# Adapter keys with streaming weights, two early x tiles at the start of attention, and identity matmuls ahead of the first transposes

## What was changed

Three parts. The identity is now loaded from ScalarE's queue behind x, instead of from the sync engine's queue behind the first weights, and 14 matmuls of the identity with itself run ahead of the first transposes. In the last block of the first feed-forward the first two transposes of attention's x come ahead of gate tile 10; their `cut_hi` follows on ScalarE behind silu 10, as soon as slice k of the up product has passed (`s_passed`), their `cut_lo` on VectorE ahead of truncation 9, and the statistics and normalisations of that x come one tile earlier. The first two q and k products swap banks and wait for the products of the last two up tiles. The adapter's keys are computed like its values, with the adapter (80 columns) stationary and 512 columns of key weights moving, masked, and turned by 4 transposes (`akT`).

```diff
@@ the inner stage on PE @@
-    def inner_pe(self, pe, b):
+    def inner_pe(self, pe, b, early=0):
         for j in range(NJ):
+            if j == NJ - 1:
+                for k in range(early):
+                    self.transpose_x(pe, b + 1, k)
             self.gate(pe, b, j)
-            self.up(pe, b, j)
+            self.up(pe, b, j, early if j == NJ - 1 else 0)
@@ half_tile, on PE @@
             mm = pe.matmul(out, lo, xT[:, HI, k, :], start=False, stop=(k == NK - 1))
+            if k < passed:
+                mm.then_inc(self.s_passed, 1)
@@ inner_act @@
+            if j == NJ - 1:
+                for k in range(early):
+                    act.wait_ge(self.s_passed, k + 1)
+                    self.cut_hi(act, b + 1, k)
             if j:
                 self.cast_inner(act, b, j - 1)
@@ inner_dve @@
             self.multiply_inner(dve, b, j)
+            if j == NJ - 2:
+                for k in range(early):
+                    self.cut_lo(dve, b + 1, k)
             if last or j < NJ - 1:
                 self.truncate_inner(dve, b, j)
@@ the last block of the first feed-forward @@
-        f1.inner_pe(pe, NB - 1)
+        f1.inner_pe(pe, NB - 1, 2)
-        f1.inner_act(act, NB - 1, cut_qkv, False)
+        f1.inner_act(act, NB - 1, cut_qkv, False, 2)
-        f1.inner_dve(dve, NB - 1, 1, True, False)
+        f1.inner_dve(dve, NB - 1, 0, True, False, 2)
@@ opening @@
-        ("constants",), ("fx", 0), ("fx", 1), ("lastsign",), ("qk", 0, 0, 0), ("fx", 2), ("fx", 3), ("cut_aw",), ("qk", 0, 0, 1),
+        ("constants",), ("lastsign",), ("qk", 0, 0, 0), ("fx", 2), ("fx", 3), ("cut_aw",), ("qk", 0, 0, 1),
@@ bank_of @@
-        return SPARE + step[2]
+        return SPARE + 1 - step[2]
@@ qk, on PE @@
                     take_long(b, "qk", c, which)
+                    if b == 0 and c == 0:
+                        pe.wait_ge(f1.s_prod, NB * NJ - 1 + which)
@@ the load of the identity, and PE's first work @@
-        sp.dma_start(ident[:, :], ident_dram).then_inc(s_ident, 16)
+        act.dma_start(ident[:, :], ident_dram).then_inc(s_ident, 16)
         pe.wait_ge(s_ident, 16)
+        for _ in range(WARM_UP):
+            pe.matmul(ps[:, GATE, 0:P], ident[:, :], ident[:, :], start=True, stop=True)
         f1.transpose_first(pe)
@@ adapter keys, on PE @@
                 pe.wait_ge(s_aw_lo, 1)
+                for k in range(NK):
+                    mm = three(out[0:8 * NA, :], lambda part: aw[:, part, k, :],
+                               lambda part: w[:, part, k, C:2 * C], k == 0, k == NK - 1)
+                mm.then_inc(s_ak_mm, 1)
+            if kind == "akT":
+                out = take_short(step)
+                pe.wait_ge(*short_read(b, "ak"))
                 for c in range(NK):
-                    for k in range(NK):
-                        mm = three(out[:, c * NA:(c + 1) * NA], lambda part: w[:, part, k, C + c * P:C + (c + 1) * P],
-                                   lambda part: aw[:, part, k, 0:NA], k == 0, k == NK - 1)
+                    mm = pe.transpose(out[:, c * 8 * NA:(c + 1) * 8 * NA], a_T[:, c * P:(c + 1) * P], ident[0:8 * NA, 0:8 * NA])
                 mm.then_inc(s_ak_mm, 1)
@@ adapter keys, on VectorE @@
-                adapter_keys().then_inc(s_short, 1)
+                dve.wait_ge(s_ak_mm, 1)
+                dve.tensor_tensor(a_T[:, :].rearrange("p (c d) -> p c d", c=NK), short[0:8 * NA, :].rearrange("p (c d) -> p c d", c=NK),
+                                  ak_mask[:, :].rearrange("p (o d) -> p o d", o=1).broadcast_to([8 * NA, NK, P]),
+                                  ALU.mult).then_inc(s_short, 1)
+            if kind == "akT":
+                flat = ak_full[:, :, :].rearrange("p h a -> p (h a)")
+                dve.wait_ge(s_ak_mm, 2)
+                dve.tensor_copy(flat, short[:, 0:NK * 8 * NA]).then_inc(s_short, 1)
                 dve.wait_ge(*short_read(*step))
-                cut_adapter_keys()
+                cut_adapter_keys(flat)
```

More of the change, by code:

```diff
@@ L161, in __init__ @@
              ("rsum", [P, NT, GH], F32), ("a_sum", [P, NT * 8], F32)])
-        (self.staging,), (self.aw, self.raw_aw, self.ak_rest, self.av_mask, self.ak_mask, self.gate) = space(
+        (self.staging,), (self.aw, self.raw_aw, self.av_mask, self.ak_mask, self.gate) = space(
             "staging", 6 * C,
             [("raw", [P, 6 * C], F32)],
-            [("aw", [P, 2, NK, 8 * NA], F32R), ("raw_aw", [P, NK, 8 * NA], F32), ("ak_rest", [P, NK * 8 * NA], F32),
-             ("av_mask", [8 * NA, P], F32), ("ak_mask", [P, 8], F32), ("gating", [P, 1], F32)])
+            [("aw", [P, 2, NK, 8 * NA], F32R), ("raw_aw", [P, NK, 8 * NA], F32),
+             ("av_mask", [8 * NA, P], F32), ("ak_mask", [8 * NA, P], F32), ("gating", [P, 1], F32)])
         (self.w_dn,), (self.w_proj, self.yT, self.v, self.o_cols, self.parts_late, self.top, self.top_neg,
@@ L199 @@
 EARLY_TILES = 6
+WARM_UP = 14
 CUT_QKV = 5, 6, 8, 9
@@ L227, in __init__ @@
             sem, ("gu_hi", "gate_lo", "up_lo", "dn_hi", "dn_lo"))
-        self.s_lo = sem("xT_lo")
+        self.s_lo, self.s_passed = sem("xT_lo"), sem("xT_passed")
         self.s_gate, self.s_up, self.s_silu, self.s_prod = map(sem, ("gate", "up", "silu_done", "product"))
@@ L325, in transpose_first, with half_tile @@
                     last.then_inc(sh.s_tr, 1)
-    def half_tile(self, pe, b, j, which, bank, free, done, cut):
+    def half_tile(self, pe, b, j, which, bank, free, done, cut, passed=0):
         xT = self.sh.xT
@@ L344, in gate, with up @@
         self.half_tile(pe, b, j, 0, GATE + j % 2, self.s_silu, self.s_gate, self.s_gate_lo)
-    def up(self, pe, b, j):
-        self.half_tile(pe, b, j, 1, self.up_bank(b, j), self.s_prod, self.s_up, self.s_up_lo)
+    def up(self, pe, b, j, passed=0):
+        self.half_tile(pe, b, j, 1, self.up_bank(b, j), self.s_prod, self.s_up, self.s_up_lo, passed)
     def down(self, pe, b, t, first, inner=range(NJ)):
@@ L501, in outer_pe, with inner_act @@
                 self.down(pe, b, t, first)
-    def inner_act(self, act, b, between=None, last=True):
+    def inner_act(self, act, b, between=None, last=True, early=0):
         for j in range(NJ):
@@ L522, in outer_act, with inner_dve @@
         self.scale(act, b, NT - 1)
-    def inner_dve(self, dve, b, start, ahead, last=True):
+    def inner_dve(self, dve, b, start, ahead, last=True, early=0):
         for j in range(NJ):
             self.multiply_inner(dve, b, j)
+            if j == NJ - 2:
+                for k in range(early):
+                    self.cut_lo(dve, b + 1, k)
             if last or j < NJ - 1:
@@ L635 @@
              ("proj", 0): 1, ("proj", 1): 0, ("proj", 2): 1, ("proj", 3): 0}
-SHORT = ("xt", "ak", "av", "ascore", "amix", "aout", "mrow", "oT", "yt")
-SET_UP = ("constants", "lastsign", "lasttrunc", "lastcast", "cut_aw", "ones", "masks", "ak", "av")
+SHORT = ("xt", "ak", "akT", "av", "ascore", "amix", "aout", "mrow", "oT", "yt")
+SET_UP = ("constants", "lastsign", "lasttrunc", "lastcast", "cut_aw", "ones", "masks", "ak", "akT", "av")
 BEFORE_FIRST = ("load", "stats", "rstd", "normal", "xt", "xlo")
@@ L670, in opening @@
         ("turn", 1, 1, 0), ("turn", 1, 1, 1), ("turn", 1, 1, 2), ("fdown", 2), ("fout", 2), ("fdown", 3), ("fout", 3),
-        ("qk", 2, 0, 0), ("av",), ("qk", 2, 0, 1), ("masks",), ("qk", 2, 0, 2), ("qk", 2, 0, 3), ("sum", 1, 1), ("ak",),
+        ("qk", 2, 0, 0), ("av",), ("qk", 2, 0, 1), ("masks",), ("qk", 2, 0, 2), ("qk", 2, 0, 3), ("sum", 1, 1), ("ak",), ("akT",),
         ("fstore", 3), ("max", 0, 0), ("max", 0, 1), ("ascore", 0), ("max", 0, 2), ("max", 0, 3), ("max", 0, 4), ("max", 0, 5),
@@ L761, in run_phases @@
     aw, ak, av, a_T, a_prob, a_max, a_sum = sh.aw, sh.ak, sh.av, sh.a_T, sh.a_prob, sh.a_max, sh.a_sum
-    raw_aw, ak_rest, ak_mask, av_mask = sh.raw_aw, sh.ak_rest, sh.ak_mask, sh.av_mask
+    raw_aw, ak_mask, av_mask = sh.raw_aw, sh.ak_mask, sh.av_mask
+    ak_rest = raw_aw[:, :, :].rearrange("p k a -> p (k a)")
     ident_b, gate, late = sh.ident_b, sh.gate, sh.late
@@ L1016, in _ @@
                 out = take_short(step)
+                pe.wait_ge(s_aw_lo, 1)
                 for k in range(NK):
@@ L1397, in _, with cut_adapter_keys @@
     def _(dve):
[L1398 to L1409, removed]
+        def cut_adapter_keys(flat):
             def ak_part(i):
@@ L1415, in cut_adapter_keys @@
             dve.wait_ge(s_ak, 1)
-            dve.tensor_tensor(ak_rest[:, :], flat, ak_part(0), ALU.subtract).then_inc(s_ak, 1)
+            dve.tensor_tensor(ak_rest, flat, ak_part(0), ALU.subtract).then_inc(s_ak, 1)
             dve.wait_ge(s_ak, 2)
-            dve.tensor_copy(ak_part(1), ak_rest[:, :]).then_inc(s_ak, 1)
+            dve.tensor_copy(ak_part(1), ak_rest).then_inc(s_ak, 1)
             dve.wait_ge(s_ak, 3)
-            dve.tensor_tensor(ak_part(2), ak_rest[:, :], ak_part(1), ALU.subtract).then_inc(s_ak, 1)
```

(3 more changed lines are left out.)

## What the kernel has to compute

```python
def ffn(x):   # x: layer norm of the input, 512 wide; inner width 1376
    xf = x / 128
    inter = silu(xf @ w_gate.T) * (xf @ w_up.T)
    inter_q = trunc(clip(inter * 128, -128, 127))
    return trunc(clip(inter_q @ w_down.T * 128, -128, 127))

def attn(x):  # 32 heads of 16, causal; x of 4 x 512 x 512
    q, k, v = split(x @ w_attn.T)            # rope on q and k
    y = softmax(mask(q @ k.T / sqrt(16))) @ v
    _, ak, av = split(adapter_wte @ w_attn.T)     # adapter_wte is 10 x 512
    y = y + gating * softmax(q @ ak.T / sqrt(512)) @ av
    return y @ w_proj.T

x = x + 0.5 * ffn(layernorm(x))
x = x + attn(layernorm(x))
x = x + 0.5 * ffn(layernorm(x))
```

## Baseline

| | |
|---|---|
| median of 3 runs | 1232.75 us (1229.92 to 1236.91) |
| the profiled execution's own time | 1229.71 us |
| its span | 1228.0 us |
| busy, share of the span | PE 96%, PEld 70%, DVE 66%, ACT 49%, POOL 29% |
| chain that ended last | PE 88%, DVE 5%, ACT 3%, issue 2% |
| granted TensorE clock, mean | 0.987 |

### Profiler output for the unedited kernel

One profiled execution on the slowest core, in us unless ns is written; L12 is line 12 of the kernel. 1 busy time (PEld: TensorE's weight loads), 2 busy tenths in 40 slices (PEclk: granted clock), 3 DMA queues, 4 the chain that ended last, 5 costly groups with the idle time before them and its releaser, 6 DMA issues.

```text
span 1228.0 us, 20047 instructions
## 1 busy us (share of the span) xinstructions
PE 1176.1 (96%) x6780; PEld 857.3 (70%) x6780; DVE 810.6 (66%) x2088; ACT 598.0 (49%) x1031; POOL 356.2 (29%) x490
## 2 busy tenths in 40 slices
PE   6999999999898999999999999998899999999997
PEld 5878888888776555556655665554578788888886
DVE  5765655656756887788778877886545555565544
ACT  4533333323522676766676667675754333333332
POOL 5710000002331356644554455356335000000000
PEclk9999999999996999999999999999999999999999
DMA  6502011031021212222212221235033210200101
GB/s 210 164 26 86 1 44 60 0 141 56 16 95 39 90 61 75 72 80 81 83 64 84 81 85 58 89 115 167 28 104 105 69 60 1 102 0 17 52 1 52
DMA packets 55198, 86.42 MB, mean 70 GB/s; under 512 B 6660, under 2 KB 27780, under 8 KB 55108
## 3 DMA queue, kind: packets, MB, share of 16 engines
q1 hardware_dynamic: 54819, 84.76, 20.4%
q10 hardware_dynamic: 288, 0.52, 0.1%
HBM read 47.12 MB, written 12.58 MB: 49 GB/s over the span
## 4 chain that ended last, share of the span: by engine, by line
PE 88%; DVE 5%; ACT 3%; issue 2%; POOL 1%; DMA 1%; ACTq 0%; DVEq 0%; POOLq 0%
PE all_ps L365 13%; PE all_ps L338 12%; PE all_ps L340 12%; PE all_ps L339 12%; PE all_ps L1123 6%; PE all_ps L1108 6%; PE all_ps L1083 5%; PE all_ps L952 5%; PE all_ps L953 5%; PE all_ps L954 5%; PE all_ps L1131 1%; PE all_ps L1069 1%; PE all_ps L1051 1%; PE all_ps L314 1%; DVE small_prod L454 1%
## 5 line engine op out<-in xcount | busy, mean ns | idle before, releaser
L1509 DVE CUSTOM_DVE_ANT_0 all_ps<-all_ps,outer_parts_late 128x384 f32<-128x384 f32 (+3 forms) x512 | 241.8, 512 | 65.5 <-PE all_ps L1083 63.9
L338 PE MATMUL all_ps<-all_xT,weights_gate_up 128*128 128x512 f32 (+1 forms) x704 | 275.2, 391 | 1.0 <-DVE all_xT L434 1.0
L340 PE MATMUL all_ps<-all_xT,weights_gate_up 128*128 128x512 f32 (+1 forms) x704 | 274.4, 390 | 0.0
L339 PE MATMUL all_ps<-all_xT,weights_gate_up 128*128 128x512 f32 (+1 forms) x704 | 274.3, 390 | 0.0
L1297 ACT ACTIVATE inner_probs<-all_ps 128x512 f32<-128x512 f32 (+1 forms) x352 | 189.1, 558 | 116.4 <-PE all_ps L1108 112.3
L365 PE MATMUL all_ps<-outer_down,inner_inter 128*128 128x512 f32 (+1 forms) x704 | 167.4, 394 | 0.3 <-ACT small_sign L410 0.3
L454 DVE SCALAR_TENSOR_TENSOR small_prod<-small_sign,small_prod 128x512 f32<-128x512 bf16 (+1 forms) x120 | 91.9, 766 | 102.2 <-ACT small_sign L397 63.2
L338 PEld LDWEIGHTS all_ps<-all_xT,weights_gate_up 128*128 128x128 f32 (+1 forms) x704 | 130.5, 185 | 31.2 <-issue 2.3
L340 PEld LDWEIGHTS all_ps<-all_xT,weights_gate_up 128*128 128x128 f32 (+1 forms) x704 | 130.5, 185 | 29.5
L339 PEld LDWEIGHTS all_ps<-all_xT,weights_gate_up 128*128 128x128 f32 (+1 forms) x704 | 130.5, 185 | 29.4
L365 PEld LDWEIGHTS all_ps<-outer_down,inner_inter 128*128 128x128 f32 (+1 forms) x704 | 130.5, 188 | 27.2 <-ACT small_sign L410 0.5
(11 more groups left out here) (134 smaller groups left out, 1752.3 us busy)
## 6 DMA issues: line engine op xcount, KB each, us to landing
weights_stacks<-weights_parts SPq DMA_DIRECT2D x384, 64.0 KB
staging_raw<-in_w_gate_up SPq DMA_DIRECT2D x17, 512.0 KB, 3.6
h<-all_res SPq DMA_DIRECT2D x32, 256.0 KB, 2.1
all_xa<-h SPq DMA_DIRECT2D x8, 1024.0 KB, 5.7
all_res<-h SPq DMA_DIRECT2D x32, 256.0 KB, 2.7
staging_raw<-in_w_downT SPq DMA_DIRECT2D x20, 256.0 KB, 2.8
all_res<-in_x SPq DMA_DIRECT2D x16, 256.0 KB, 3.6
out_y<-all_res SPq DMA_DIRECT2D x16, 256.0 KB, 2.1
```

Source lines behind the costliest of these rows:

```text
L338: pe.matmul(out, hi, xT[:, HI, k, :], start=(k == 0), stop=False)
L339: pe.matmul(out, hi, xT[:, LO, k, :], start=False, stop=False)
L340: mm = pe.matmul(out, lo, xT[:, HI, k, :], start=False, stop=(k == NK - 1))
L1509: ins = dve.tensor_tensor_reduce(scores, scores, late[:, T - m:T], 1.0, -3e38, ALU.add, ALU.max, top[:, g % 2, t, h:h + 1])
```

## Timing with the edit

The edit hardly moved the run time (-0.48%).

The changed kernel takes 1226.92 us (median of 9 runs, 1224.91 to 1230.32) against 1232.63 us for the kernel before (9 runs, 1229.92 to 1236.91). The ratio is 0.9952, with a 95% interval of 0.9935 to 0.9968: about 5.9 us less, somewhere between 3.9 and 8.0.

What follows compares the result with a forecast made beforehand. TensorE was taken to bound the kernel, with 88% of the chain of waits. Savings of 1.5 + 2.7 + 4.6 + 0.5 = 9.3 us off 1232.75 us gave 1223.5 us, range 1217 to 1230.

Steps and rivals of the forecast that it cites:

- the streaming form of the adapter's keys: Adapter's keys: 8.76 us falls to 4.2 us, with a mask wait and 4 transposes added, so 4.6 us less.
- the early slices: Seam: TensorE runs straight into the first q product, saving 2.7 of the 5 us that idle time and slow clock cost.
- Slice 2: First q product at the seam: part of the idle time moves ahead of this slice, starting about 328.5 us, before 330.67.
- The step that failed: Start: if identity matmuls bring the clock up in time, 16 transposes save 0.09 us each, about 1.5 us.
- The half microsecond for a better clock behind the keys: Scores behind the adapter's keys: the clock doesn't fall as far, about 0.5 us more saved.
- the likeliest outcome named: Whole kernel: faster by over 0.5%, chance 0.74; within 0.5% had 0.22.
- The way to the other side: Seam: early cuts delay the third slice, half clock over 32 q and k matmuls costs 6.4 us, about 1239; slower by over 0.5%: 0.04.

## Looking back

### Why the prediction came out as it did

**The main cause** of the 5.9 us, by the trace and by the size measured alone, is the streaming form of the adapter's keys. It cut the stretch from the first key matmul to the first unit of scores from 8.76 to 4.25 us, and put alone into the kernel before it gave a ratio of 0.9962 (0.9942 to 0.9981), 4.7 us. The whole change without it gave 0.9971 (0.9957 to 0.9985) against 0.9952 with it, a step of only about 2.3 us. Each of these times is uncertain by about 2 us, so the times alone don't rank this cause above the second; the trace does. The step was forecast at 4.6 us and the trace shows 4.5. Its terms came out: twelve streaming matmuls, a wait of 0.94 us for the mask, four transposes. What it didn't say is where the time came from. The old form issued 48 matmuls of 10 columns, 0.11 us apart until the clock fell to its half level within the stretch and 0.21 us apart behind that. At the full clock they would have taken some 5.3 us, so most of the 4.5 us is half clock that the new form escaped: its stretch took 4.22 to 4.25 us in four profiles, all at the full clock, the old one 6.4 to 9.5 us in six. The size thus hung on the one trace of before: against the profile of before with 6.9 us the same step wins only 2.6 us.

**The second cause** is the early slices: alone they gave 0.9966 (0.9948 to 0.9984), 4.2 us. Two transposes of attention's x and their cuts come before the last tile, so that TensorE need not wait at the seam. They were forecast at 2.7 us. The mechanism was seen rightly, idle time that moves ahead of slice 2 (the third of four slices of x in the first product). Slice 2 was put at 328.5 us and came at 329.07; less the 0.9 us by which this trace started later, that is 328.2, so this step was right. What missed is the half clock behind it, which the 2.7 us needed to be gone. It lasted from about 329.5 to 333 us, and the 18 matmuls from slice 2 to the outer stage took 5.8 us, 4.5 in the kernel before. So the seam itself won 1.2 us in the trace. With the early slices alone, in a profile without that half clock, the seam was 2.7 us shorter than in the trace of before on record (317.2 against 319.9 us), as forecast. What still held slice 2 is the order on VectorE: with the early cuts put behind the truncation of tile 9, the wait ahead of slice 2 fell from 2.01 to 0.51 us and slice 2 came 0.8 us earlier. The outer stage came 2.4 us earlier there, as that profile had no half clock at the seam; but neither had one of the four profiles with the wait of 2.01 us, so the half clock is not shown to follow from the order. That the runs give these slices more than the seam shows was not forecast, and its cause stays open.

**The step that failed** is the one on the start: "if the identity matmuls bring the clock up in time ... about 1.5 us goes". They do bring it up, and the transposes took 1.91 us instead of 3.54. But the forecast never asked when the identity lands and how long 14 of these matmuls take. It lands at 7.82 us, they take 5.41 us (4.85 to 6.20 in four profiles), and the transposes start at 13.07 instead of 10.75 us. The first product matmul came 0.9 us later, not 1.5 us earlier: 2.4 us of the miss. Without the matmuls it came at 15.30 us, as before. Alone, with the moved load, they gave 0.9997 (0.9979 to 1.0014). That they don't cost more over many runs has a likely reason, which was argued and not isolated: in two of the six profiles without identity matmuls (one of the kernel before, one with the early slices alone) the clock rose only at about 19 us, at a cost of 1.6 to 1.8 us, which the four profiles with identity matmuls never showed.

**The half microsecond for a better clock behind the keys** didn't appear: in the 24 us behind the start of the first unit of scores the changed kernel had a granted clock of 0.70, the three profiles of before 0.72, 0.71 and 0.64. The half clock came behind the new keys all the same, 0.50 from 374 to 384 us.

**The sum** was 9.3 us and the measured gain 5.9. By the traces it would be 4.5 + 1.2 - 0.9 = 4.8 us at the first unit of scores, where 8.8 had been forecast (9.3 less the half microsecond behind it). By the runs of single parts it would be 4.7 + 4.2 + 0.4 = 9.3 us, the forecast's figure, which the whole change doesn't reach; each of the three is uncertain by about 2 us, so this doesn't show that the parts disturb each other, and it is no support for the forecast's terms. The time of 1226.92 us lies in the range of 1217 to 1230, but the likeliest outcome named, faster by over 0.5%, was missed by a little (0.48%).

**The way to the other side**, TensorE idle as long as before and then the half clock over all of the first q and k products, showed in part: the wait was 2.01 us against 3.17, and the half clock lasted some 3.5 us. The forecast priced it for 32 matmuls at 0.2 us, 6.4 us; there are 24 between the first product and the outer stage, so by its own price it is 4.8 us.

### What to carry to other kernels

Before matmuls are put in to raise the clock, look up when their operand lands and what each costs at the half clock; what runs past the moment at which the real work is ready is lost, whatever the clock does. When work is pulled ahead, look at the in-order engine that gets it: two cuts ahead of a truncation that was ready cost VectorE 2.36 us of idling, and TensorE 0.8 us later. Here 48 matmuls with the small operand of 10 columns moving were better turned round into 12 that stream 512 columns, even at the price of four transposes. A saving that is read from one trace contains that trace's clock: the old keys took 6.4 to 9.5 us, by the stretch that fell on the half clock.

### What the runs showed of the hardware

The same program took from 1227.3 to 1237.7 us in 21 runs, with mean granted clocks from 0.981 to 0.989, and the time follows the clock (1227.3 us at 0.989, 1235.5 to 1237.7 us at 0.981): three profiles of it gave spans of 1225.5, 1228.0 and 1235.6 us at 0.989, 0.987 and 0.981. The clock rose at very different times after the same first transposes (product matmuls at the full rate from 15.3 us in two profiles, from 19.05 us in the third), and the same wait of 3.17 us was followed by a half-clock stretch in two of the three, the wait of 2.01 us of the early slices in three profiles of four. An idle time of one length thus did not settle whether the clock fell. It also fell while TensorE was busy: 0.9 to 4.3 us into the 48 matmuls of 10 columns, in all six profiles that had them. The Trainium skill, TensorE: Matmul & The Clock Gate, Part 1, says that what the gate goes by is free-running and does not restart with the kernel, so that the point of the rise varies; that the rise moved between these three profiles agrees with it. A gain of a few microseconds in such a kernel is therefore not to be read from two spans: here they stood at 1228.0 and 1228.6 us while the runs differed by 5.9 us.
